# Column-tiling the six float32 gate products of each chunk in a graph-network kernel

## The diff under test

Each gate product is written as four products. Product j takes 32 columns of the weights (128x32), the same 256 columns of h or of the sum, and writes PSUM partitions 32j to 32j+31. The order is gate by gate, and within a gate tile by tile. The two 128x128 float32 transposes ahead of `gates_of_h` stay as they were. No wait and no other engine's work is changed; the increment that tells VectorE that the gates are done now sits on the last of the twelve products of `gates_of_sum`.

```diff
-                    pe.matmul(ps_r, lhsT=whhT[:, W[0]], rhs=h_c, start=True, stop=False, skip_group_check=True)
-                    pe.matmul(ps_z, lhsT=whhT[:, W[1]], rhs=h_c, start=False, stop=False, skip_group_check=True)
-                    pe.matmul(ps_hn, lhsT=whhT[:, W[2]], rhs=h_c, start=True, stop=False, skip_group_check=True)
+                    for g, ps in enumerate((ps_r, ps_z, ps_hn)):
+                        for j in range(4):
+                            pe.matmul(ps[32 * j:32 * j + 32, :], lhsT=whhT[:, g * P + 32 * j:g * P + 32 * j + 32], rhs=h_c,
+                                      start=(g != 1), stop=False, skip_group_check=True)
 
                 def gates_of_sum(m):
                     pe.wait_ge(s_ready, m + 1)
-                    pe.matmul(ps_r, lhsT=wfT[:, W[0]], rhs=S_sb, start=False, stop=True, skip_group_check=True)
-                    pe.matmul(ps_z, lhsT=wfT[:, W[1]], rhs=S_sb, start=False, stop=True, skip_group_check=True)
-                    pe.matmul(ps_in, lhsT=wfT[:, W[2]], rhs=S_sb, start=False, stop=True, skip_group_check=True).then_inc(gates_done, 1)
+                    for g, ps in enumerate((ps_r, ps_z, ps_in)):
+                        for j in range(4):
+                            mm = pe.matmul(ps[32 * j:32 * j + 32, :], lhsT=wfT[:, g * P + 32 * j:g * P + 32 * j + 32], rhs=S_sb,
+                                           start=False, stop=True, skip_group_check=True)
+                    mm.then_inc(gates_done, 1)
```

## What the kernel has to compute

```python
def step(h, _):
    messages = h[col] @ W_msg.T + b_msg
    agg = jax.ops.segment_sum(messages, row, num_segments=num_nodes)
    gi = agg @ W_ih.T + b_ih
    gh = h @ W_hh.T + b_hh
    i_r, i_z, i_n = jnp.split(gi, 3, axis=-1)
    h_r, h_z, h_n = jnp.split(gh, 3, axis=-1)
    r = jax.nn.sigmoid(i_r + h_r)
    z = jax.nn.sigmoid(i_z + h_z)
    n = jnp.tanh(i_n + r * h_n)
    h_new = (1.0 - z) * n + z * h
    return (h_new, None)
...
h = jnp.maximum(_layernorm(x, axis=-1), 0.0)
x = x + ref(h, edge_index, ...)      # five steps
```

## Where the time went without the edit

| what | before |
|---|---|
| median of 3 runs | 4637.27 us (4636.27 to 4642.24) |
| profiled execution: time, span | 4654.49 us, 4652.7 us |
| TensorE matmul busy | 4110.3 us (88%), 101,894 records |
| TensorE weight load busy | 3326.2 us (71%), 101,895 records |
| VectorE busy | 3229.8 us (69%) |
| ScalarE busy | 2590.6 us (56%) |
| GpSimd busy | 2597.7 us (56%) |
| mean granted TensorE clock | 0.97 |
| chain that ended last, by engine | PE 67%, DVE 17%, issue 8%, ACT 6% |

### Its profile

How to read it: one execution, slowest core, us unless ns; L and a number is a source line. 1 busy time by engine, 2 the same in 40 slices (tenths; PEclk the granted TensorE clock), 3 DMA queues, 4 the chain that set the end, 5 groups by cost and what they waited for, 6 DMA issues and landing times.

```text
span 4652.7 us, 220695 instructions
## 1 busy us (share of the span) xinstructions
PE 4110.3 (88%) x101894; PEld 3326.2 (71%) x101895; DVE 3229.8 (69%) x5931; ACT 2590.6 (56%) x5040; POOL 2597.7 (56%) x2704
## 2 busy tenths in 40 slices
PE   3656477889999999999999999999999999999998
PEld 1232366667777878888877788877888777888886
DVE  6799988856666666666666666666666666666665
ACT  5600089955555555555555555555555555555554
POOL 0000000056667767777766677776777666777775
PEclk8878799999999999999999999999999999999999
DMA  3000065555555555555555555555555555665654
GB/s 96 1 2 1 2 234 213 208 168 170 157 167 172 172 156 172 173 172 171 168 160 153 167 171 173 173 168 158 171 171 163 165 170 155 181 182 181 182 178 131
DMA packets 305552, 712.71 MB, mean 153 GB/s; under 512 B 62516, under 2 KB 182625, under 8 KB 304366
## 3 DMA queue, kind: packets, MB, share of 16 engines
q1 hardware_dynamic: 217950, 518.38, 32.0%
q0 software_dynamic: 86672, 180.15, 16.0%
HBM read 587.47 MB, written 110.82 MB: 150 GB/s over the span
## 4 chain that ended last, share of the span: by engine, by line
PE 67%; DVE 17%; issue 8%; ACT 6%; DMA 1%; DVEq 1%; SPq 0%; POOL 0%; ACTq 0%
PE f_ps_c L823 20%; PE f_ps_a L810 11%; PE f_ps_b L810 10%; PE f_ps_c L831 5%; PE f_ps_d L864 3%; ACT f_hr L616 3%; DVE f_ring L1208 3%; DVE f_ring L1035 2%; PE f_ps_d L858 2%; PE f_ps_d L859 2%; PE f_ps_c L851 2%; PE f_ps_d L860 2%; PE f_ps_d L866 2%; PE f_ps_d L865 2%; PE f_ps_c L871 2%
## 5 line engine op out<-in xcount | busy, mean ns | idle before, releaser
L548 POOL DMA_INDIRECT f_ring<-fast_hrows,f_ring x2450 | 2360.8, 964 | 1914.1 <-issue 1347.1
L823 PE MATMUL f_ps_c<-f_ring 128*32 128x256 f16 x39200 | 2024.8, 273 | 61.4 <-issue 43.3
L629 ACT CAST f_ring<-f_ps_a 128x512 f16<-128x512 f32 x1470 | 853.0, 587 | 1350.9 <-PE f_ps_a L810 1310.3
L1208 DVE CAST f_ring<-f_ps_b 128x512 f16<-128x512 f32 x735 | 505.5, 688 | 1053.4 <-PE f_ps_b L810 1049.7
L823 PEld LDWEIGHTS f_ps_c<-f_ring 128*32 128x32 fp8e4 x39200 | 1109.8, 97 | 161.7 <-issue 66.9
L629 ACT CAST f_ring<-f_ps_b 128x512 f16<-128x512 f32 x1715 | 982.4, 584 | 171.7 <-PE f_ps_b L810 150.6
L810 PE MATMUL f_ps_b<-f_hr,f_ring 128*32 128x256 f16 x19600 | 1030.0, 274 | 39.3 <-issue 38.5
L810 PE MATMUL f_ps_a<-f_hr,f_ring 128*32 128x256 f16 x19600 | 1012.8, 274 | 26.7 <-issue 19.1
L831 PE MATMUL f_ps_c<-f_ring 128*32 128x256 f16 x9800 | 761.0, 273 | 12.3 <-issue 11.6
L1208 DVE CAST f_ring<-f_ps_a 128x512 f16<-128x512 f32 x980 | 668.8, 682 | 55.8 <-PE f_ps_a L810 53.1
L810 PEld LDWEIGHTS f_ps_b<-f_hr,f_ring 128*32 128x32 fp8e4 x19600 | 552.0, 97 | 148.3 <-issue 138.5
(11 more groups left out here) (264 smaller groups left out, 5373.6 us busy)
## 6 DMA issues: line engine op xcount, KB each, us to landing
f_ring<-fast_adj_o SPq DMA_DIRECT2D x245, 800.0 KB
f_ring<-fast_adj_e SPq DMA_DIRECT2D x245, 640.0 KB
fast_adj_o<-f_ring SPq DMA_DIRECT2D x49, 800.0 KB, 3.4
f_ring<-fast_hrows,f_ring POOLq DMA_INDIRECT x2450
fast_adj_e<-f_ring SPq DMA_DIRECT2D x49, 640.0 KB, 3.0
f_ring<-fast_deg SPq DMA_DIRECT2D x245, 128.0 KB
fast_hrows<-f_hr SPq DMA_DIRECT2D x196, 128.0 KB
fast_hrows<-f_hr SPq DMA_DIRECT2D x1, 6272.0 KB, 24.0
```

Of the source, the lines that this page charges most:

```text
L548: nc.gpsimd.indirect_dma_start(Gr[q % GRING], None, hrows[s % 2][0:GQ * 4 * P, :], bass.IndirectOffsetOnAxis(ap=idx_rows[:, c, u:u + 1], a ...
L629: nc.scalar.copy(Gx[b], X[b]).then_inc(evac_a, 1)
L823: pe.matmul(R[n % 2][32 * j:32 * j + 32, u * CW:(u + 1) * CW], lhsT=o[:, k * P + 32 * j:k * P + 32 * j + 32], rhs=kept[:, u * CW:(u + 1) * ...
L1208: nc.vector.tensor_copy(Gx[b], X[b]).then_inc(evac_d, 1)
```

## Expected

TensorE was taken to bound the kernel: 2.58 us a chunk lost to record order minus 0.31 us of shape changes gives 556 us over 245 chunks, so 5193 us, plus some 10 us for added records: 5205 us, range 4560 to 5400.

## Measured

New time over old: 1.0418, so slower.

The changed kernel takes 4831.03 us (4814.92 to 4861.46) against 4639.76 us before in the same comparison: a ratio of 1.0418, 95% interval 1.0364 to 1.0471. It is slower by 191 us, or 0.78 us for each of the 245 chunks.

A forecast was written before the change was run, and what follows sets the result against it.

The forecast's parts named there:

- two opposite mechanisms: Gate products: tile records held in program order, 5193 us before some 10 us for records; or four tiles overlapping fully, 4561 us.
- The two records of one tile product must follow each other, and the next tile's first record can't run beside the first, so that each of the 24 tile products costs 0.215 us.: Gate products on TensorE: program order limits overlap, so a chunk takes 5.16 us instead of 2.58.
- A change of the tile shape costs 0.31 us a chunk around the gates of the sum, and only moves at the gates of h.: Gates of the sum: tiling removes 0.31 us a chunk; at h the full-shape transposes ahead keep a shape change.
- What TensorE gains in a chunk should reach the end nearly in full.: Whole loop, 245 chunks: TensorE bounds it, busy 698.00 of 730 us, so its gain or loss carries through.
- Some 10 us for 72 more matmul and weight-load records a chunk.: TensorE records added by the gate tiles: an estimated 10 us on top of 5193 us.
- the strongest way to the other side: Gate products: four float32 tiles overlap fully despite the order, saving only 0.31 us a chunk, 4561 us; chance of faster 0.22.

## Review

### Why the prediction was right in direction and range by luck, and wrong in its reason

The main cause: TensorE runs out of instructions while the two adjacency loads of a chunk (1.44 MB together) occupy the DMA engines. The change puts more instructions into just these 5 us, 228 TensorE records instead of 142. TensorE's idle time with no releaser in the loop rose from 113 to 323 us, and with both loads cut to 64 KB each it was 0 and 14 us and the changed kernel was the faster one, 4499.09 us against 4544.32 us.

**Slower, 5205 us, between 4560 and 5400.** The direction was right, and 4831.03 us lies in the range, but both by luck: the range spanned two opposite mechanisms, and the sum came out slower through a cost that does not exist. It held 568 us of added time; 191 came, from elsewhere.

**The two records of one tile product must follow each other, and the next tile's first record can't run beside the first, so that each of the 24 tile products costs 0.215 us.** This step failed. It was to add 2.58 us a chunk on TensorE. The 24 records of twelve float32 products took 1.29 us from the first to the next group, 0.43 us for four products, exactly the time of one full-width product. The records start in fours, four within 0.02 us and the next four 0.215 us later, so four float32 tile products overlap fully when they are written tile by tile. Other orders were not tried, and which record of which tile starts with which is not shown by the trace.

**A change of the tile shape costs 0.31 us a chunk around the gates of the sum, and only moves at the gates of h.** Right. From the last float16 group ahead of the gates of the sum to the first one behind them it took 1.71 us before and 1.40 us after. At the gates of h, from the start of the transposes to the next float16 group, it was 1.67 us (2509.80 to 2511.47) before and 1.69 us (2601.80 to 2603.49) after. The 0.31 us gained at the gates of the sum are 76 us over 245 chunks. The Trainium skill states in "TensorEngine Tiling (Array Packing)" (Key Properties) that a change of the tiling mode drains TensorE; the two blocks agree with it.

**What TensorE gains in a chunk should reach the end nearly in full.** It did not. The 76 us were gained and more was lost behind them, in float16 groups that the change doesn't touch.

**Some 10 us for 72 more matmul and weight-load records a chunk.** This term was mis-sized, and it is the whole outcome. The records brought 210 us of idle time. Every one of the 251 stops over 0.3 us in the loop begins an exact multiple of 256 TensorE records behind the last, and an instruction packet holds 256. Beside that, the granted clock was at its lower level (1.2 GHz) for 106 us of the loop instead of 31, nearly always beside a stop of about 2 us or more (one from 1195 us, behind a stop of 2.14 us that ended at 1193.47; one from 1304 us, behind 1.97 us that ended at 1302.95); 75 us at half speed are some 38 us of work. The account closes: 210 + 38 - 76 = 172 us, against 175 us between the profiled spans.

The same loss appears without any column-tiled gate: 24 instructions of waiting a chunk beside the old products made the kernel slower by 127 us with the loads (4766.73 us) and by 4 us without them (4548.18 against 4544.32 us). And with not one instruction added, the loads issued half a chunk later, on top of dense float16 products, gave 5021.50 us with 324 us of such idle time; much of the rest is waits of other kinds, 181 us of them VectorE's for the reload of x in the last step. That four tiles might overlap was named ahead as the strongest way to the other side, with 4561 us; the overlap came, but the time didn't.

The profile of before held the hint: the costliest matmul group lists its idle time as issue 43.3 us, and the instruction queue moves 800 packets. The 8% "issue" of its chain is no such hint, for the chain of the same kernel with the loads cut has 8% as well, and there TensorE has no "issue" idle at all. This kernel already stopped for instructions, and even 24 more a chunk cost it 127 us.

What stays open: why the idle is not in proportion to the added instructions (24 of them a chunk brought 106 us, 36 brought 147, 72 brought 210), and in what way an instruction packet is held up by the loads; the traces show only that few start before the burst ends (in 22% of the chunks of the changed kernel, and in 95% with the loads cut).

### What to carry to other kernels

In an unrolled kernel with small products like this one, count instructions as a stream with a rate of its own, and look for idle stretches of TensorE that nothing in the kernel ends. A split that costs no TensorE time can still lose; here it did because it made the instructions dense in the same microseconds in which bulk loads run. Before accepting such a split, look at what the DMA queues do at that moment; here the slow gate products, with few instructions, covered most of the burst, and that cover was lost when they were made dense.

### What the runs showed of the hardware that was not expected

- Four column tiles of a float32 product, written one behind the other, run at once like float16 ones: 24 records in 1.29 us, where three full-width products need 3 x 0.43 us.
- TensorE's instructions come in packets of 256. In the kernel before it stopped 302 to 499 records after the start of the last packet that came in time, and went on 2.2 to 3.1 us after the start of the next. A burst of 1.44 MB over about 5 us was enough to delay one packet to 8.07 us after the last.
- Instructions that only wait on a long-reached semaphore are free for TensorE behind a product of 0.43 us (4 us for 5,880 of them), and yet cost 127 us through the supply.
